# Loops over expert tiles and projection groups written out as straight code

## The edit

Both loop helpers give plain integers now: the tile loop runs over all 71 tiles, and the group loops over all 8 groups, in the text of the program. Every engine does the same operations in the same order with the same waits; what is a register (tile and group numbers, wait values, offsets made of them) becomes a constant, except the expert number, which is still loaded from memory for each tile. The first four tiles on VectorE had been written out before as well.

```diff
-        def groups(eng):
-            with eng.Fori(0, NG // 2 - 1) as i:
-                for par in range(2):
-                    yield i, par, 2 * i + par, True
-            for par in range(2):
-                yield NG // 2 - 1, par, NG - 2 + par, par == 0
+        def groups():
+            for g in range(NG):
+                yield g // 2, g % 2, g, g + 1 < NG
...
-            for i, par, g, more in groups(dve):
+            for i, par, g, more in groups():
...
-        def tile_loop(eng, emit, ahead=0):
-            for i in range(ahead * TURN):
-                emit(i, i % TURN)
-            with eng.Fori(ahead, ST // TURN - 1) as j:
-                for k in range(TURN):
-                    emit(TURN * j + k, k)
-            for i in range(ST // TURN * TURN - TURN, ST):
+        def tile_loop(emit):
+            for i in range(ST):
                 emit(i, i % TURN)
...
-            tile_loop(pe, emit)
+            tile_loop(emit)
...
-            tile_loop(act, emit)
+            tile_loop(emit)
...
-            tile_loop(dve, emit, 1)
+            tile_loop(emit)
```

More of the change, by code:

```diff
@@ L487, in _ @@
             copy_turned(0, 0)
-            for i, par, g, more in groups(act):
+            for i, par, g, more in groups():
                 def middle(n):
@@ L548, in _ @@
             turn(0, 0)
-            for i, par, g, more in groups(pe):
+            for i, par, g, more in groups():
                 pe.wait_ge(s["xT_ready"], KD * (g + 2))
@@ L591, in _ @@
                 sp.sem_inc(stored[n], STORED)
-            for i, par, g, more in groups(sp):
+            for i, par, g, more in groups():
                 b, t0 = g // (NG // B), (g % (NG // B)) * G
```

## The program it belongs to

```python
# x: (2, 2048, 256) float32; 16 heads of 16; H = 512; E = 8; TOP_K = 2
x = x + attn_a(layernorm(x))     # causal attention
x = x + ffn(layernorm(x))
x = x + attn_b(layernorm(x))     # full attention, with a cross-product term in the scores
x = x + ffn(layernorm(x))        # the same weights again

def ffn(hidden):
    flat = hidden.reshape(T, d)
    router_probs = softmax(flat @ router_w + router_b)
    topk_probs, topk_idx = top_k(router_probs, TOP_K)
    weights = zeros_like(router_probs).at[arange(T)[:, None], topk_idx].add(topk_probs)
    shared_out = gelu(flat @ sw1 + sb1) @ sw2 + sb2
    h1 = gelu(einsum('td,edh->teh', flat, rw1) + rb1[None])
    expert_out = einsum('teh,ehd->ted', h1, rw2) + rb2[None]
    return shared_out + einsum('ted,te->td', expert_out, weights)
```

## The kernel as it stood

| what | value |
|---|---|
| median of the timed runs | 3640.7 us |
| the profiled execution: time, span | 3642.16 us, 3640.4 us |
| mean granted clock of TensorE | 0.958 |
| TensorE matmul busy | 3356.3 us, 92% |
| VectorE, ScalarE, GpSimd busy | 2708.2, 2088.3, 482.2 us |
| experts loop, first to last "up" matmul (L1442) | A 1157.3 to 1454.4 us, B 3266.1 to 3563.7 us |
| projection A, projection B, first to last L557 | 62.4 to 150.7 us, 1542.2 to 1683.4 us |
| instruction queue q8 | 352 packets, 5.77 MB |

### One profiled run, no edit

The page is one execution under the profiler, slowest core; times in us unless marked ns, Lnnn a source line. Parts: engine busy times, 40 slices in busy tenths (PEclk is TensorE's granted clock), DMA queues, the critical chain, the costliest instruction groups (busy, mean ns, idle before and its releaser), DMA issues. The chain is left out here.

```text
span 3640.4 us, 114969 instructions
## 1 busy us (share of the span) xinstructions
PE 3356.3 (92%) x47180; PEld 2438.0 (67%) x47181; DVE 2708.2 (74%) x5463; ACT 2088.3 (57%) x2835; POOL 482.2 (13%) x805
## 2 busy tenths in 40 slices
PE   5799999999877999787999999999999998779998
PEld 3467777677545666442688888887888886456665
DVE  4699999999574222566999999999999995652224
ACT  2567777777521333164677777777777777113331
POOL 1000000000031444000000000000000000404440
PEclk7889999999989999898999999999999999789999
DMA  5611111111230111364011100011100000301114
GB/s 172 234 60 53 61 53 48 57 59 53 85 112 19 62 62 59 107 199 151 26 31 36 34 29 29 29 31 37 35 29 29 29 31 24 139 8 62 62 62 150
DMA packets 194860, 241.20 MB, mean 66 GB/s; under 512 B 31976, under 2 KB 160104, under 8 KB 194152
## 3 DMA queue, kind: packets, MB, share of 16 engines
q1 hardware_dynamic: 172548, 195.82, 16.9%
q0 software_dynamic: 13632, 37.24, 3.2%
q10 hardware_dynamic: 8228, 1.56, 0.2%
HBM read 128.36 MB, written 105.64 MB: 64 GB/s over the span
## 5 line engine op out<-in xcount | busy, mean ns | idle before, releaser
L1030 DVE TENSOR_REDUCE mxB<-MB 128x1 f32<-128x512 f32 x2048 | 1327.2, 689 | 9.1 <-PE MB L875 8.2
L994 ACT ACTIVATE PRB<-SB 128x1024 f32<-128x1024 f32 x1024 | 1047.1, 1026 | 310.4 <-PE SB L875 309.1
L875 PE MATMUL MB<-KSB,QSB 114*32 114x512 bf16 x8192 | 970.6, 387 | 22.8 <-DMA KSB<-kx_pieces 21.8
L875 PE MATMUL SB<-QSB,KSB 116*32 116x512 bf16 x8192 | 711.4, 380 | 0.0
L934 PE MATMUL OB<-PRB,VhB 128*32 128x256 f32 x8192 | 707.0, 380 | 0.9 <-ACT OsbB L986 0.7
L994 ACT ACTIVATE PRA<-SA 128x1024 f32<-128x1024 f32 (+1 forms) x576 | 562.6, 978 | 233.0 <-PE SA L875 230.6
L1030 DVE TENSOR_REDUCE mxA<-MA 128x1 f32<-128x512 f32 x768 | 504.5, 687 | 60.8 <-PE MA L875 46.0
L875 PE MATMUL MA<-KSA,QSA 96*32 96x512 bf16 (+3 forms) x5120 | 473.6, 356 | 30.2 <-DMA KSA<-k_pieces 19.6
L875 PEld LDWEIGHTS MB<-KSB,QSB 114*32 114x32 bf16 x8192 | 367.9, 95 | 133.3 <-DVE mxB L1030 39.3
L934 PEld LDWEIGHTS OB<-PRB,VhB 128*32 128x32 f32 x8192 | 398.0, 111 | 70.2 <-issue 13.4
L875 PEld LDWEIGHTS SB<-QSB,KSB 116*32 116x32 bf16 x8192 | 370.6, 98 | 74.2 <-ACT PRB L994 6.9
(11 more groups left out here) (329 smaller groups left out, 3865.0 us busy)
## 6 DMA issues: line engine op xcount, KB each, us to landing
QSA<-q_pieces SPq DMA_DIRECT2D x32, 384.0 KB
QSB<-q_pieces SPq DMA_DIRECT2D x32, 384.0 KB
KSA<-k_pieces SPq DMA_DIRECT2D x31, 384.0 KB
KSB<-k_pieces SPq DMA_DIRECT2D x31, 384.0 KB
XN_allA<-y_rows SPq DMA_DIRECT2D x32, 256.0 KB, 3.0
XN_allB<-y_rows SPq DMA_DIRECT2D x32, 256.0 KB, 3.0
q_pieces<-PCA SPq DMA_DIRECT2D x16, 384.0 KB, 3.0
k_pieces<-PCA SPq DMA_DIRECT2D x16, 384.0 KB, 3.2
```

The costliest lines, as they stand in the source:

```text
L875: last = nc.tensor.matmul(out[32 * j:32 * j + 32, :], weights[:, 32 * j:32 * j + 32], moving, start=start, stop=stop)
L994: nc.scalar.activation(PR[(u * NS + x) % NP][:, lo:], SP_[x % 2][:, lo:], ACT.Exp)\
L1030: last = nc.vector.tensor_reduce(out, scores_in, AX.X, ALU.max)
```

## Expected

The prediction took TensorE to set the pace in the tile stages: 3640.7 - 19.2 (jumps) + 1 (projections) = 3622.5, with a little of the loops' slow start 3622 us, range 3614 to 3630 us.

## Measured

New time over old: 0.9939, so faster.

The changed kernel takes 3619.7 us (median of 4 runs, 3614.83 to 3621.8) against 3641.5 us for the kernel before on the same chip (3638.98 to 3643.22). The ratio is 0.9939, with an interval of 0.9922 to 0.9956, which is 16.0 to 28.4 us of 3641.5. The forecast was 3622 us in a range of 3614 to 3630 us.

The account below looks back on a forecast made before the run.

Parts of the forecast that it names:

- TensorE sets the pace of the tile stages: Tile stages: TensorE is busy nearly without a gap at clock 1.00, other engines wait; 0.64 us per four tiles lies on its path.
- A jump costs 0.64 us: TensorE's tile loop: four looped tiles take 17.05 us, four written out 16.41; 15 jumps go per stage, 19.2 us for two.
- the slow start of the loop: Start of each loop: a little of it may go too, taking the sum from 3622.5 to 3622 us.
- The jumps of ScalarE and VectorE bring nothing: Loops of ScalarE and VectorE: their jumps fall into idle time, so removing them gains nothing.
- Straight code costs projection B 0.53 us for a pair of groups: Projection B: looped pair 37.74 us, pair reaching into written-out part 38.27; three more pairs lose 1.6 us, both projections about +1.
- Fetching long straight code could stall TensorE: Tile stages, rival: DRAM fetches stall 1.5 us every four tiles, costing 45 us, so 3667 us; chance of over 0.2% slower 0.03.

## Afterwards

### Why the prediction was right, but for the projections

The kernel went from 3641.5 to 3619.7 us, within the forecast of 3622 us (3614 to 3630). The main cause is the jumps back of TensorE's tile loop: 15 in each of the two experts stages, about 0.6 us each, on the engine that is full. From the first to the last "up" matmul of the routed tiles, the stages went from 297.1 and 297.6 us to 287.9 and 288.0, together 18.8 us. With TensorE's tile loop alone written out, and the loops of all other engines kept, both stages took 287.9 us and the kernel 3622.3 us, 17 us under the kernel before on the same chip.

Point by point:

- *TensorE sets the pace of the tile stages, so all that it loses at a jump is on the path.* Right. In straight code it is busy for 286.78 of 288 us, and every tile comes 4.10 to 4.12 us after the last, apart from the first two and the very last. Putting eight tiles into a pass instead (6 jumps for 15) gave 292.2 and 292.3 us and 3628.1 us in all, between the two kernels as the count of jumps says.
- *A jump costs 0.64 us, read as the difference between four looped tiles and four of the tail that was written out already; 15 of them, twice, are 19.2 us.* Right in the mechanism and nearly in the size: 18.8 us measured. Averaged over the 15 passes that start with a jump, the price is 0.58 us in the first stage and 0.62 us in the second, as the steps at the jump are not all alike (4.41 to 4.64 us); the pass from which 0.64 was read was one of the longer ones. The other 0.4 to 0.5 us of each stage is the slow start of the loop, between its first and second tile (4.27 and 4.21 us before, 3.76 and 3.83 us after). The prediction named that start and allowed half a microsecond in all; it gave about 1 us. The waits that the profile names "issue" (4.1 us in all in the second stage) would have given less than half of the gain. The larger part is wider spacing: TensorE stays busy by the profile, but its steps are about 4.5, 4.2 and 4.2 us in place of 4.10. The Trainium skill, Advanced Engine Details and Errata, section Control Flow Timing, has about 51 ns for a plain branch and 108 ns for a compare and branch; no run here shows the branch by itself, and what a jump costs the full engine here was several times that.
- *The jumps of ScalarE and VectorE bring nothing.* Nearly. Written out alone, they took 1.2 and 1.3 us off the stages while TensorE kept its loop (ratio of the whole kernel 1.0001, with an interval of 0.9991 to 1.0011); with TensorE written out there was nothing left for them.
- *Straight code costs projection B 0.53 us for a pair of groups, so the two projections lose about 1 us.* This step failed. It took the difference between two pairs of groups for the price of straight code. In the profile of the changed kernel projection B got 2.0 us shorter and projection A 0.3 us longer, 1.7 us gained where 1 us of loss was put; the pairs of groups 1 to 3 and 3 to 5 took 36.84 and 36.71 us, against 37.68 and 37.74 us looped. With the group loops alone written out the same pairs took 37.95 and 38.04 us, projection B 0.8 us more and projection A 0.9 us less than in the kernel before, and the kernel 0.9996 of its time (0.9987 to 1.0006). Groups of the same straight code came 18.3 to 18.6 or 19.5 to 19.8 us apart, with a wait for ScalarE's copy of 1.2 to 1.6 or 2.5 to 2.7 us. So one pair says nothing of straight code, and the effect on the projections, of either sign, is too small for these runs; what decides between the short and the long step stays open.
- *Fetching long straight code could stall TensorE, by 1.5 us every four tiles.* It didn't, and the 1.5 us was a supposition, worked out from no row. The second stage has one wait for "issue", of 0.2 us at its start, and 4.10 to 4.12 us a tile from the third on, though 15 packets of TensorE's instructions are fetched in it where the looped stage had 2. The Trainium skill, Runtime: NRT & Kernel Launch, section Instruction fetch mechanics, says that the sequencer fetches the next page of a straight program while it executes the current one, which hides most of the cost; by that rule there should be little or no stall, and the trace agrees.

The median fell by 21.8 us and the profiled span by 27.3, which is more than the 18.8 us of the tile stages. The interval of the ratio (16.0 to 28.4 us) holds 18.8. In the profiled pair, parts with unchanged code make up most of what goes beyond the tile stages, and the changed kernel's profile had less time at the lower level of TensorE's clock, 1.2 GHz (294 against 307 us). So the last 3 us of the median may be the projections, scatter, or both.

What stays open is what the sequencer does in the 0.6 us. It is not a fetch: between 3280 and 3535 us of the looped kernel, where all 15 jumps of the second stage lie, the queue that brings TensorE's instructions moved no packet. The runs show that the price belongs to TensorE's jump, that it does not depend on whether the body has four or eight tiles, and that it reaches into the third tile; not which instruction takes it.

### What to carry to other kernels

Price a loop's jump on the full engine by comparing equal work with and without a jump, from start to start, and not by the idle time shown at the jump, which here was less than half. Average over several passes, as neighbouring ones differed by up to 0.1 us here. Write out, or lengthen, the loop of the engine that is full first: that alone brought all of the tile stages' gain, and doubling the body brought about half. Before a slower written-out tail is taken for a price of straight code, look whether equal code is equally slow elsewhere, and at what granted clock each piece ran.

### What was not expected

- The price of a jump lasts for three tiles: in passes of four the steps are about 4.5, 4.2, 4.2 and 4.10 us. The third step shrinks from 4.20 to 4.14 us when ScalarE and VectorE stop jumping, although TensorE waits for neither by the profile.
- Projection B moves between executions. Its length in one profile, 139.2 to 146.1 us in this study, says little about a change of 2 us: the profiles with 143.9 us and more have a mean granted clock of 0.96 in the stage, and those with 142.0 us and less one of 0.98 to 0.99.
